# Dense rows of 258 columns for both parts of W2, and three spacers less in SBUF

## What was changed

The high and the low part of W2 both get dense rows of 258 floats (1032 bytes); the low part's last two columns are set to zero once, on GpSimd. All three matmuls of a W2 split product now have 258 columns and write the same PSUM range, and `split_product` loses its separate output for the low product. The spacers behind W2 (16 floats), ahead of `zt_hi` (104 floats) and ahead of `u` (24 floats) go. Counted from the declared sizes, the tiles from `x_in` to `x1` come to lie 2048 bytes lower in each partition, those from `zt_hi` to `u0` 2464 bytes lower, and those from `u` on 2560 bytes lower. No engine's order of work is altered.

```diff
-    W2ROW = D + P
...
-        w2_hi, w2_lo = sb("w2_hi", [P, HC, W2ROW], F32R), sb("w2_lo", [P, HC, D], F32R)
-        sb("spacer_x", [P, 16])
+        w2_hi, w2_lo = sb("w2_hi", [P, HC, W2N], F32R), sb("w2_lo", [P, HC, W2N], F32R)
...
-        sb("spacer_z", [P, 104])
         zt_hi, zt_lo = sb("zt_hi", [P, DC, GN], F32R), sb("zt_lo", [P, DC, GN], F32R)
...
         u0 = sb("u0", [P, GR, W2N])
-        sb("spacer_u", [P, 24])
         u = sb("u", [P, GR, D])
...
-            def split_product(o, w, m, first, last, low=None):
+            def split_product(o, w, m, first, last):
 
                 for j, (a, b) in enumerate(((1, 0), (0, 1), (0, 0))):
-                    mm = nc.tensor.matmul(o if low is None or b == 0 else low, w[a], m[b], start=first and j == 0,
-                                          stop=last and j == 2)
+                    mm = nc.tensor.matmul(o, w[a], m[b], start=first and j == 0, stop=last and j == 2)
...
                     mm = split_product(ps[:, W2_BANK[k], 0:W2N],
                                        (h_hi[:, hc, k * N:(k + 1) * N], h_lo[:, hc, k * N:(k + 1) * N]),
-                                       (w2_hi[:, hc, 0:W2N], w2_lo[:, hc, :]), hc == 0, hc == HC - 1,
-                                       ps[:, W2_BANK[k], 0:D])
+                                       (w2_hi[:, hc, :], w2_lo[:, hc, :]), hc == 0, hc == HC - 1)
...
-                V.tensor_tensor(w2_lo[:], w2_c[:], w2_hi[:, :, 0:D].bitcast(F32),
+                V.tensor_tensor(w2_lo[:, :, 0:D], w2_c[:], w2_hi[:, :, 0:D].bitcast(F32),
                                 ALU.subtract).then_inc(s["w2_lo_ready"], 1)
...
                 Q.memset(w2_hi[:, :, D:W2N].bitcast(F32), 1.0 / DH)
+                Q.memset(w2_lo[:, :, D:W2N].bitcast(F32), 0.0)
```

More of the change, by code:

```diff
@@ L418, in w2_last @@
                                            (h_hi[:, hc, k * N:(k + 1) * N], h_lo[:, hc, k * N:(k + 1) * N]),
-                                           (w2_hi[:, hc, 0:W2N], w2_lo[:, hc, :]), hc == 0, hc == HC - 1,
-                                           ps[:, LAST_BANK[k], 0:D])
+                                           (w2_hi[:, hc, :], w2_lo[:, hc, :]), hc == 0, hc == HC - 1)
                         if hc == HC - 1:
```

## What the kernel has to compute

```python
x = _layernorm(x + _L0_gnn_ref(x, adj, nodemask, Wqk, Wv))
# _L1_gnn_ref:
h = relu(hypergraph_conv(x, adj, W1, b1))      # 256 -> 512
h = layer_norm(h, gamma, beta)                 # over the 512 hidden values
y = hypergraph_conv(h, adj, W2, b2)            # 512 -> 256
x = _layernorm(x + (y + x))
# hypergraph_conv: H = (adj != 0); w = first row of adj
#   Dn = 1 / (H @ w), Be = 1 / column sums of H
#   out = Dn * (H @ (Be * (H^T @ (x @ W^T)))) + b
```

## Where the time went without the edit

| | |
|---|---|
| median of 3 runs | 407.05 us (407.02 to 407.46) |
| profiled execution, time | 408.26 us |
| profiled execution, span | 406.5 us, granted clock 0.996 |
| TensorE busy | 393.7 us, 97% |
| VectorE, ScalarE, GpSimd busy | 335.2, 283.5, 217.0 us |

### One profiled run, no edit

One profiled execution on the slowest core, in us unless ns is written; L12 is line 12 of the kernel. 1 busy time (PEld: TensorE's weight loads), 2 busy tenths in 40 slices (PEclk: granted clock), 3 DMA queues, 4 the chain that ended last, 5 costly groups with the idle time before them and its releaser, 6 DMA issues. The chain is left out here.

```text
span 406.5 us, 8049 instructions
## 1 busy us (share of the span) xinstructions
PE 393.7 (97%) x2696; PEld 356.7 (88%) x2696; DVE 335.2 (82%) x1103; ACT 283.5 (70%) x499; POOL 217.0 (53%) x200
## 2 busy tenths in 40 slices
PE   8999999999999999999999999999999999999991
PEld 7888889999898999999899998988999898999770
DVE  2477898897989889798988979897897989887884
ACT  3549575868859496785949688694868859585564
POOL 0834556565555656565565656455565555644132
PEclk9999999999999999999999999999999999999998
DMA  8832406161441616044161613317150441410004
GB/s 258 303 78 34 175 3 207 54 165 49 93 161 54 207 53 194 27 102 147 54 206 55 182 46 100 141 54 206 54 188 20 100 160 54 155 54 27 2 0 156
DMA packets 19633, 44.50 MB, mean 109 GB/s; under 512 B 4356, under 2 KB 4740, under 8 KB 19588
## 3 DMA queue, kind: packets, MB, share of 16 engines
q1 hardware_dynamic: 19016, 42.94, 32.7%
q10 hardware_dynamic: 576, 1.05, 0.7%
HBM read 35.56 MB, written 8.42 MB: 108 GB/s over the span
## 5 line engine op out<-in xcount | busy, mean ns | idle before, releaser
L276 PE MATMUL ps<-w_hi,h_lo 128*128 128x258 f32 x256 | 73.4, 287 | 0.0
L276 PE MATMUL ps<-w_lo,h_hi 128*128 128x256 f32 x256 | 72.5, 283 | 0.0
L276 PE MATMUL ps<-w_hi,h_hi 128*128 128x258 f32 x256 | 72.2, 282 | 0.0
L1024 POOL TENSOR_TENSOR q<-sq 128x512 f32<-128x512 f32 x31 | 43.1, 1389 | 40.5 <-ACT sq L532 40.5
L525 ACT ACTIVATE h<-ps,vec_cols 128x512 f32<-128x512 f32 x64 | 43.8, 684 | 14.5 <-PE ps L276 13.8
L276 PE MATMUL ps<-zt_hi,w_lo 128*128 128x512 f32 x128 | 53.3, 416 | 0.0
L1013 POOL TENSOR_TENSOR u_lo<-u,u_hi 128x512 fp32r<-128x512 f32 x28 | 36.0, 1285 | 28.6 <-ACT u_hi L539 24.9
L276 PE MATMUL ps<-zt_hi,w_hi 128*128 128x512 f32 x128 | 50.5, 394 | 0.0
L276 PE MATMUL ps<-zt_lo,w_hi 128*128 128x512 f32 x128 | 50.3, 393 | 0.0
L555 ACT ACTIVATE x<-r,nmr,rstd 128x256 f32<-128x256 f32 x64 | 33.3, 591 | 23.6 <-DVE nmr L736 23.6
L276 PEld LDWEIGHTS ps<-w_hi,h_lo 128*128 128x128 f32 x256 | 48.6, 190 | 0.0
(11 more groups left out here) (131 smaller groups left out, 1112.6 us busy)
## 6 DMA issues: line engine op xcount, KB each, us to landing
xt_in<-in_xt SPq DMA_DIRECT2D x16, 512.0 KB, 7.7
x_in<-in_x SPq DMA_DIRECT2D x16, 512.0 KB, 7.2
out_x<-y SPq DMA_DIRECT2D x15, 512.0 KB, 2.6
at_in<-in_adj_t SPq DMA_DIRECT2D x16, 256.0 KB, 5.4
a_in<-in_adj SPq DMA_DIRECT2D x16, 256.0 KB, 5.4
mask_in<-in_nodemask SPq DMA_DIRECT2D x16, 256.0 KB, 6.1
dn_rows<-dn_dram SPq DMA_DIRECT2D x16, 256.0 KB, 4.8
f<-in_w_t SPq DMA_DIRECT2D x2, 512.0 KB, 9.4
```

Of the source, the lines that this page charges most:

```text
L276: mm = nc.tensor.matmul(o if low is None or b == 0 else low, w[a], m[b], start=first and j == 0, stop=last and j == 2)
L1024: Q.tensor_tensor(q1[:, half, :], sq[:, 2 * half, :], sq[:, 2 * half + 1, :], ALU.add).then_inc(s["q1_ready"], 1)
```

## On the chip

The edit hardly moved the run time (+0.38%).

The changed kernel takes 408.83 us (median of 5 runs, 408.49 to 409.31) against 407.05 us (5 runs, 407.00 to 408.04): ratio 1.0038, 95% interval 1.0023 to 1.0053. Timed again in a second session it took 408.70 us against 407.51 us: 1.0030 (1.0018 to 1.0042). It is slower by 1.2 to 1.8 us.

A forecast was written before the change was run, and what follows sets the result against it. The prediction took TensorE, busy 23.00 of 23.00 us in a steady step, to bound the kernel. Only the added columns, 0.24 us, were summed onto the 407.05 us before; it forecast 407.4 us, between 406.4 and 409.3 us.

The forecast's parts named there:

- the likeliest case: Whole kernel: time within 0.2% of the kernel before, chance 0.50; faster by more had 0.12, slower by more 0.38.
- TensorE as the bound: W2 stage: TensorE busy 23.00 of 23.00 us in a steady step, so a product's gain or loss goes straight into time.
- Two more columns: W2 low products: 256 of them grow from 256 to 258 columns, 0.92 ns each, 0.24 us in all.
- The "1 ns too much" of mixed widths: W2 products: mixed widths cost about 1 ns each above the column rate; equal widths might return up to 0.8 us.
- Placement: W2 rows every 1032 bytes, later tiles 2048 to 2560 bytes lower: unpriced, could lose little or much, hardly gain.
- The strongest rival: 768 W2 products: moved rows and tiles cost some 3 ns each, 2.3 us, giving 409.5 us; slower by over 0.2%: 0.38.
- Two terms at nothing: GpSimd's extra memset lies ahead of a 9.03 us wait, and the subtraction writing W2's low part keeps its size: no cost.

## Afterwards

### Why the prediction held in its time, and which steps of it were wrong

The prediction said: TensorE is full in every steady step, so any change of a product's cost goes straight into the time; two more columns on 256 low products add 0.24 us; equal widths might give back up to 0.8 us; the new placement of the tiles has no price in the trace, can mostly only lose, and is the way to a slower kernel. It gave 407.4 us, 406.4 to 409.3 us, with a change within 0.2% likelier (0.50) than slower by more (0.38). The kernel took 408.83 us against 407.05 us, and 408.70 against 407.51 us in a second session. That is inside the range, but it is slower by over 0.2%, so the likeliest case was the wrong one of the three. The time fell inside the range by the range's width: the sum had only the columns, 0.24 us, and the term that made the difference stood in it at nothing. The range also ended below the 409.5 us of the rival that the prediction itself called the strongest.

**Main cause.** Most of the loss comes from the removal of two unused spacers, which moves the tiles from `zt_hi` to `u0` by 416 bytes and those from `u` on by 512 bytes, in a kernel whose W2 has dense rows of 258 columns. With the two spacers put back and all else of the change kept, the kernel took 407.65 us beside 408.70 us for the whole change and 407.51 us for the kernel before, on one chip. The profile shows no new wait for it: TensorE is busy 23.00 of 23.00 us in a steady step before and after, and the distances between matmuls grow by a few nanoseconds each. (The work goes in steps, one for each group of graphs; a stage's time below is the sum of the distances between starts of its matmuls, per step, as the median of 13 full steps.) Removing the spacers from the dense kernel slows the 24 hidden-layer (W1) products of a step from 5.820 to 5.881 us and the 48 W2 products from 5.859 to 5.887 us. It also makes the 12 output products faster, from 1.496 to 1.469 us, but the kernel keeps nothing of that: the next W1 products wait for VectorE's output sum, which starts only when VectorE is done with the sum before it, and the 8 products ahead of them stretch from 0.815 to 0.845 us. All in all the mean step grows from 23.66 to 23.71 us, 0.69 us over 13 steps of the 1.05 us timed.

**TensorE as the bound: right, with an exception.** The prediction took every gain or loss of a product to go straight into the time. It was said of W2, and there the step grows with the stage. It doesn't hold in one stretch of each step: in 12 of the 13 full steps the second half of the W1 products starts 0.05 to 0.06 us after the end of VectorE's output sum, with and without the spacers, and from the transpose of the attention column to the start of that sum it is 2.45 us (median) in either kernel. What the output products and a quarter of the W1 products gain or lose in between is taken up there, though TensorE's busy time shows no gap. The steady step went from 23.62 us (mean, one late step left out) to 23.71 and 23.72 us in two traces, and 0.09 to 0.10 us times 13 steps is the 1.2 us that the whole change costs in the second session; the first gave 1.8 us.

**Two more columns: 0.24 us that no run shows.** With 258 columns in all three products and rows of 1280 bytes, the kernel took 407.40 us against 407.52 us; the interval of that ratio, 0.9991 to 1.0009, would also hold 0.24 us. Its W2 products took 0.081 us a step more, where the column rate gives 16 times 0.92 ns, 0.015 us. But its rows of W2 are not those of before, and dense rows with the old columns add the same 0.081 us. In the one pair with equal rows and addresses the two columns make the stage shorter, from 5.878 to 5.859 us. So the nanoseconds that depend on the layout of W2 are larger than two columns, and the columns can't be told from them.

**The "1 ns too much" of mixed widths: wrong.** The prediction compared the W2 products (119.4 ns) with one stretch of 23 V products (117.8 ns), and took the second as the plain rate. Another step of the same trace has those V products (the attention values) at 113.9 ns. The stretch it had picked was one of the four slow ones of thirteen; against the faster one the W2 products are some 5 ns too long, not 1 ns. Against the kernel before nothing was given back by equal widths: every kernel with 258 columns in all three products has its W2 stage at 5.805 to 5.888 us, before 5.797 us. With dense rows on both sides they did give back 0.019 us a step, 0.4 ns a product, but in one trace of each, and the times (407.70 and 407.78 us) don't show it.

**Placement: named as a risk, put at nothing in the sum; this is the step that failed.** The strongest rival was 3 ns on each W2 product, 2.3 us in all. Measured are 1.9 ns on each W2 product (0.091 us over 48) and 2.4 ns on each W1 product (0.057 us over 24), whose operands have the same shapes and rows as before. The rival looked only at the stage whose tiles were rewritten; W1, whose tiles merely moved, lost as much per product. Net of the stages that became faster, and of what VectorE's sum takes up, it is 1.2 us, about half the rival's 2.3 us. The prediction gave "no change" the larger chance because no row priced the move; with a full TensorE and several tiles moved, that was no reason to put it at zero.

**The parts, one by one, don't show it.** W2 rows and columns without the new placement: 1.0006 (0.9998 to 1.0015). The two spacers gone with the old W2: 1.0006 (0.9997 to 1.0015). Each is within the noise; the whole is 1.0030 and 1.0038. By the means of the steps they add 0.05 and 0.02 us, the whole 0.10 us. A part of it can be named: removing the spacers ends nearly all steps with the slow V products, in either kernel (4 of 13 with the old W2 and 5 of 13 with the dense one, to none, or one in the other trace of the changed kernel), and W1 loses about 0.06 us in both. But the dense kernel loses 0.028 us in its W2 products where the old W2 loses 0.017 us, and in the stage behind them, the products of `xt` with `m`, it loses 0.011 us where the kernel with the old W2 gains 0.017 us. Whether the two parts truly reinforce each other in time stays open, as their intervals, added up, reach 1.0030.

**What stays open.** Why an address costs anything isn't settled. An offset within 64 bytes was the first guess, and it fell: with the tiles from `zt_hi` to `u0` 32 bytes above their place in the changed kernel, which is the old place within 64 bytes, and those from `u` on 512 bytes above, W1 stayed slow (5.864 us) and W2 was fast (5.805 us), time 1.0009 (1.0000 to 1.0018); with 128 bytes in place of the 32 the time was 1.0014 (1.0005 to 1.0023). It is also not a stage's own addresses alone. With only the two spacers taken out of the kernel before, the operands of the V products stay where they were, and yet their slow steps went from 4 of 13 to none. And the output products took 1.496, 1.484 and 1.480 us in three kernels in which all that they read lies at the same addresses. Traffic of the other engines on the same memory, or the phase in which one stage hands over to the next, could both do it; no run here separates them. On the first of the two, the Trainium skill, page "SBUF — State Buffer", section "Who interferes with whom", names one single place of contention among the engines, the port pair that VectorE and GpSimd share, and says that TensorE never waits on another engine there; by that page the first would be out. No run here tests it: that the W1 products went from 5.820 to 5.881 us with nothing changed but spacers fits either.

Two terms at nothing held: the extra memset on GpSimd lies ahead of a wait that still lasts 8.20 us, and with it and the subtraction of W2's low part in rows of 1280 bytes the kernel took 407.40 us against 407.52 us. The 407.4 us forecast is 0.1 us above what its terms give, 407.05 and 0.24 us, which changes no judgement here.

### What to carry to other kernels

When one engine is full for the whole step, where tiles lie can be part of the cost: unused spacers of 416 and 96 bytes between tiles were worth 1.05 of 408.70 us here. So a change that "only" compacts a layout should not stand in the sum at nothing without a reason. Of eight layouts timed here, one lost 0.3 to 0.4%, one 0.14%, and the other six 0.1% or less. A full TensorE can still follow another engine at one point of each step: look for starts that keep a fixed distance to that engine's end. An edit meant to change one thing (the columns) may move another (the rows), so compare it with the run that moves the other alone. Don't take the rate of a product from one stretch of the trace; take the same stage in all steps, as it may have two speeds. And compare the profiled spans only after looking for a late step in one of them: here one late DMA hid most of the difference.

### What the runs showed of the hardware

- A product of 128x256 in float32r for which the profile shows no wait comes at two speeds in this kernel, 113.9 and 117.8 ns from start to start at a granted clock of 1.00. The V stage of 24 such products (attention values) takes 2.83 to 2.86 or 2.93 us in the 13 full steps of all ten traces, and nothing between; which one changes from step to step. With the two spacers gone from the kernel before none of the 13 steps has the slow one, with dense rows alone seven have it. The Trainium skill, page "TensorE: Matmul & The Clock Gate", section "Wait — 56ns, not 53.3ns?", gives back-to-back matmuls the columns at 2.4 GHz and about 2.5 ns. For 256 columns an estimate by that page is 109.2 ns; the trace is 4.7 and 8.6 ns above it, and this excess is what differs between steps.
- Stage medians repeat to the nanosecond where it was tried: the two traces of the changed kernel, from two sessions, have W1 at 5.880 and 5.881 us, W2 at 5.888 and 5.887 us. Their counts of slow V steps differ, one and none. So stage medians can tell kernels apart that timing can't: 0.017 us of 5.8 us is well above that repeat, and a time 1.0006 of the other, 0.2 us of 407 us, is inside its interval.
- Moving all tiles from `x_in` on by 2048 bytes changed no stage's median by more than 0.01 us (W1 5.827 and 5.820 us, W2 5.859 us both times).
- A stage can change its speed though nothing that it reads has moved: with two spacers elsewhere gone, the V products had no slow step in 13 where the kernel before has four, and the products of `xt` with `m` went from 2.764 to 2.747 us.
